# The last two chunks' second products: other banks, one half of 256 columns, one addition to the residual

**Trace summary.** How to read it: one execution, slowest core, us unless ns; L and a number is a source line. 1 busy time by engine, 2 the same in 40 slices (tenths; PEclk the granted TensorE clock), 3 DMA queues, 4 the chain that set the end, 5 groups by cost and what they waited for, 6 DMA issues and landing times. The chain is left out here.

```text
span 2385.2 us, 32275 instructions
## 1 busy us (share of the span) xinstructions
PE 2285.0 (96%) x11030; PEld 1922.5 (81%) x11030; DVE 1913.1 (80%) x2911; ACT 1610.0 (68%) x2621; POOL 1096.9 (46%) x814
## 2 busy tenths in 40 slices
PE   2799999999999999999999999978999999999997
PEld 1688888888888888888888888857888888888886
DVE  4677878777877778777787788457999999999997
ACT  5567557657657756756756754538888888888884
POOL 1242433433433334334333343235767767676763
PEclk9899999999999999999999999989999999999998
DMA  9669859858968957966966951211121212121211
GB/s 201 149 154 217 187 140 214 198 138 198 208 146 187 230 124 185 233 142 161 234 154 150 235 123 36 88 47 45 54 80 54 80 54 80 54 80 54 73 43 53
DMA packets 170661, 315.18 MB, mean 132 GB/s; under 512 B 30465, under 2 KB 81153, under 8 KB 163329
## 3 DMA queue, kind: packets, MB, share of 16 engines
q1 hardware_dynamic: 165888, 296.34, 52.4%
q10 hardware_dynamic: 4608, 16.78, 1.9%
HBM read 262.68 MB, written 50.33 MB: 131 GB/s over the span
## 5 line engine op out<-in xcount | busy, mean ns | idle before, releaser
L1044 PE MATMUL bank<-unit_hi,feat 128*128 128x512 f32 x4096 | 1021.5, 392 | 21.3 <-ACT unit_hi L571 16.8
L1044 PEld LDWEIGHTS bank<-unit_hi,feat 128*128 128x128 f32 x4096 | 770.4, 189 | 181.7 <-ACT unit_hi L571 17.8
L571 ACT CAST unit_hi<-at 128x1024 fp32r<-128x1024 f32 x512 | 535.1, 1048 | 391.7 <-PE bank L1054 390.8
L797 DVE TENSOR_TENSOR unit_lo<-at,unit_hi 128x1024 fp32r<-128x1024 f32 x368 | 484.6, 1326 | 233.3 <-ACT unit_hi L571 231.8
L702 POOL TENSOR_TENSOR unit_lo<-at,unit_hi 128x1024 fp32r<-128x1024 f32 x144 | 355.9, 2471 | 675.6 <-ACT unit_hi L571 675.6
L1054 PE MATMUL bank<-unit_lo,feat 128*128 128x512 f32 x2048 | 549.7, 390 | 2.9 <-DVE unit_lo L797 2.6
L1054 PEld LDWEIGHTS bank<-unit_lo,feat 128*128 128x128 f32 x2048 | 386.0, 189 | 84.5 <-DVE unit_lo L797 3.0
L1451 PE MATMUL bank<-w2s,s_hi 128*128 128x512 f32 x1024 | 365.8, 401 | 3.2 <-DVE out L1342 3.2
L1268 POOL TENSOR_TENSOR sum_sq<-sum_sq,sq 128x512 f32<-128x512 f32 x224 | 292.8, 1307 | 77.8 <-ACT sq L1234 36.7
L1453 PE MATMUL bank<-w2s,s_lo 128*128 128x256 f32 x1024 | 288.6, 282 | 0.0
L1245 ACT ACTIVATE hid<-bank,b_sb 128x512 f32<-128x512 f32 x256 | 176.0, 688 | 97.6 <-PE bank L1427 96.9
(11 more groups left out here) (97 smaller groups left out, 2639.8 us busy)
## 6 DMA issues: line engine op xcount, KB each, us to landing
sum_rows<-adj SPq DMA_DIRECT2D x404, 256.0 KB, 5.1
x_rows<-adj SPq DMA_DIRECT2D x152, 256.0 KB, 7.3
third<-adj SPq DMA_DIRECT2D x148, 256.0 KB, 6.9
feat_x<-x SPq DMA_DIRECT2D x256, 64.0 KB, 4.8
third<-x SPq DMA_DIRECT2D x512, 32.0 KB, 3.4
x_scratch<-x SPq DMA_DIRECT2D x32, 512.0 KB, 6.2
agg_scratch<-agg_rows ACTq DMA_DIRECT2D x32, 512.0 KB, 7.6
agg_raw<-agg_scratch SPq DMA_DIRECT2D x32, 512.0 KB, 4.2
```

What stands on the lines that cost most here:

```text
L571: act.copy(ring_view(unit_hi, b, c, u), at_unit(b, c, u)).then_inc(hi_ready, 1)
L797: dve.tensor_tensor(ring_view(unit_lo, b, c, u), at_unit(b, c, u), ring_view(unit_hi, b, c, u).bitcast(F32), ALU.subtract).then_inc(dve_lo, 1)
L1044: pe.matmul(outs[ob], feat[:, t, part_of, ob * P:(ob + 1) * P], hi[:, tt, :], start=(t == 0 and part_of == 0), stop=False)
```

**Starting point.**

| what | before |
|---|---|
| time, median of 3 | 2388.36 us |
| profiled execution: its own time | 2387.02 us |
| profiled execution: span in the trace | 2385.2 us |
| busy share PE / DVE / ACT / POOL | 96 / 80 / 68 / 46 % |
| granted TensorE clock, mean | 0.985 |
| PE busy and granted clock, 2341 to 2347 us | 3.02 of 6.00 us, 0.59 |
| PE busy and granted clock, 2347 to 2352.5 us | 5.50 of 5.50 us, 0.52 |
| PE busy and granted clock, 2352.5 to 2361 us | 8.50 of 8.50 us, 1.00 |

**Task.**

```python
agg = epsilon * x + adj @ x
h = agg @ W1 + b1                       # 256 -> 1024
h = silu(rmsnorm(h, rms_weight))        # over the 1024
out = h @ W2 + b2                       # 1024 -> 256, the "second dense product"
x = layernorm(x + out)
```

**Change tried.** The second products of chunks 30 and 31 are written by a new function, `last_products`, with three matmuls of 256 columns, all into the first half of a bank, so that VectorE adds once. Chunk 30 gets two free banks (tiles 0 and 1) and two of the usual ones (tiles 2 and 3); the row sums of chunk 31's squares come after its third block, and the spreading of chunk 31's rms factor between its two pairs of tiles. Chunk 31 takes tiles 0 to 2 block by block up to block 5, then finishes tile by tile. VectorE waits for a tile, not for the chunk.

```diff
--- before.py
+++ after.py
@@ -40,7 +40,6 @@
 DEG_EPS = 1e-5
 RMS_EPS = 1e-6
 FILL = 2
-TAIL_SPREAD = 0
 
 
 def build(nc, x, adj, w0, bias0, eps, w1, b1, rms_w, w2, b2, y):
@@ -1103,7 +1102,7 @@
         sq_ps = psum[6]
         r_ps = psum[7]
 
-        last_ps = [*h_ps, sq_ps, r_ps]
+        last_ps = [[*h_ps, o_ps[0], o_ps[1]], [o_ps[2], o_ps[3], sq_ps, r_ps]]
 
         b2_in = sem("b2_in")
         ones_set = sem("ones_set")
@@ -1123,6 +1122,7 @@
         shi_ready = sem("shi_ready")
         slo_ready = sem("slo_ready")
         w2_done = sem("w2_done")
+        tile_done = sem("tile_done")
         x1_biased = sem("x1_biased")
         half_added = sem("half_added")
         o_read = sem("o_read")
@@ -1151,7 +1151,8 @@
 
         def product_banks(m, o):
 
-            return last_ps if isinstance(m, int) and NJ * m + o == NC - 1 else o_ps
+            i = NJ * m + o
+            return last_ps[i - (NC - 2)] if i >= NC - 2 else o_ps
 
         def there(m, o, back):
 
@@ -1333,13 +1334,22 @@
                 n = (NJ * m + o) * TPC + t
                 v = out[:, o % 2, t, :]
                 bank = product_banks(m, o)[t]
+                i = NJ * m + o
                 if t == 0:
-                    dve.wait_ge(w2_done, (NJ * m + o + 1) * HK)
+                    if i < NC - 2:
+                        dve.wait_ge(w2_done, (i + 1) * HK)
                     wait(dve, out_stored[o % 2], used(m, o) * TPC * 16)
                 dve.wait_ge(x1_biased, n + 1)
-                dve.tensor_tensor(v, bank[:, 0:D], x1_in[:, o % 2, t, :], ALU.add).then_inc(half_added, 1)
-                dve.wait_ge(half_added, n + 1)
-                dve.tensor_tensor(v, v, bank[:, D:2 * D], ALU.add).then_inc(o_read, 1)
+                if i < NC - 2:
+                    dve.tensor_tensor(v, bank[:, 0:D], x1_in[:, o % 2, t, :], ALU.add).then_inc(half_added, 1)
+                    dve.wait_ge(half_added, n + 1)
+                    dve.tensor_tensor(v, v, bank[:, D:2 * D], ALU.add).then_inc(o_read, 1)
+                else:
+                    if i == NC - 2 and t == TPC - 1:
+                        dve.wait_ge(w2_done, (i + 1) * HK)
+                    else:
+                        dve.wait_ge(tile_done, (i - (NC - 2)) * (TPC - 1) + t + 1)
+                    dve.tensor_tensor(v, bank[:, 0:D], x1_in[:, o % 2, t, :], ALU.add).then_inc(o_read, 1)
                 dve.wait_ge(o_read, n + 1)
                 dve.bn_stats(bstats[:, t, :], v).then_inc(o_stats, 1)
                 dve.wait_ge(o_stats, n + 1)
@@ -1430,31 +1440,73 @@
                             sum_squares(m, o - 1)
                         if there(m, o, 1) and h == 5:
                             spread_rms(m, o - 1)
-                if there(m, o, 1) and not there(m, o, 0):
-                    sum_squares(m, o - 1)
-                if there(m, o, 2):
-                    banks = product_banks(m, o - 2)
-                    if isinstance(m, int) and i == 2:
+                if there(m, o, 2) and i < NC:
+                    if i == 2:
                         pe.wait_ge(w_ready, 2)
-                    if banks is last_ps:
-
-                        pe.wait_ge(h_ready, NC * HK)
-                        pe.wait_ge(mean_ready, NC)
-                        pe.wait_ge(z_ready, NC * HK)
                     for h in range(HK):
                         pe.wait_ge(slo_ready, (i - 2) * HK + h + 1)
                         for t in range(TPC):
-                            if h == 0 and banks is o_ps:
+                            if h == 0:
 
                                 wait(pe, o_read, (i - 3) * TPC + t + 1)
                             cols = slice(t * P, (t + 1) * P)
-                            pe.matmul(banks[t][:, :], s_hi[:, h, cols], w2s[:, h, :, :].rearrange("p s d -> p (s d)"),
+                            pe.matmul(o_ps[t][:, :], s_hi[:, h, cols], w2s[:, h, :, :].rearrange("p s d -> p (s d)"),
                                       start=(h == 0), stop=False)
-                            last = pe.matmul(banks[t][:, 0:D], s_lo[:, h, cols], w2s[:, h, 0, :],
+                            last = pe.matmul(o_ps[t][:, 0:D], s_lo[:, h, cols], w2s[:, h, 0, :],
                                              start=False, stop=(h == HK - 1))
                         last.then_inc(w2_done, 1)
-                        if h == TAIL_SPREAD and not there(m, o, 0) and there(m, o, 1):
-                            spread_rms(m, o - 1)
+                elif there(m, o, 2):
+                    last_products(m, o)
+
+            def product(banks, h, t):
+
+                cols = slice(t * P, (t + 1) * P)
+                for s in range(2):
+                    pe.matmul(banks[t][:, 0:D], s_hi[:, h, cols], w2s[:, h, s, :], start=(h == 0 and s == 0), stop=False)
+                return pe.matmul(banks[t][:, 0:D], s_lo[:, h, cols], w2s[:, h, 0, :], start=False, stop=(h == HK - 1))
+
+            def last_products(m, o):
+
+                i = NJ * m + o
+                banks = last_ps[i - NC]
+                if i == NC:
+                    pe.wait_ge(h_ready, NC * HK)
+                    for h in range(HK):
+                        pe.wait_ge(slo_ready, (i - 2) * HK + h + 1)
+                        for t in (0, 1):
+                            last = product(banks, h, t)
+                            if h == HK - 1:
+                                last.then_inc(tile_done, 1)
+                        if h == 2:
+                            sum_squares(m, o - 1)
+                    spread_rms(m, o - 1)
+                    for t in (2, 3):
+                        pe.wait_ge(o_read, (i - 3) * TPC + t - 1)
+                        last = product(banks, 0, t)
+                        if t == 3:
+                            last.then_inc(w2_done, 1)
+                    for h in range(1, HK):
+                        for t in (2, 3):
+                            last = product(banks, h, t)
+                            if h == HK - 1 and t == 2:
+                                last.then_inc(tile_done, 1)
+                        last.then_inc(w2_done, 1)
+                else:
+                    pe.wait_ge(o_read, (i - 3) * TPC)
+                    pe.wait_ge(mean_ready, NC)
+                    for h in range(HK - 2):
+                        pe.wait_ge(slo_ready, (i - 2) * HK + h + 1)
+                        for t in (0, 1, 2):
+                            product(banks, h, t)
+                    pe.wait_ge(slo_ready, (i - 1) * HK)
+                    for t in (0, 1, 2):
+                        for h in range(HK - 2, HK):
+                            last = product(banks, h, t)
+                        last.then_inc(tile_done, 1)
+                    pe.wait_ge(z_ready, NC * HK)
+                    for h in range(HK):
+                        last = product(banks, h, 3)
+                    last.then_inc(tile_done, 1)
 
             over_steps(pe, step)
 
```

**After the run.** New time over old: 0.9978, so close to no change.

The kernel now takes 2382.78 us (median of 17 runs, 2381.42 to 2384.10) against 2387.74 us before (17 runs, 2386.45 to 2389.61): a ratio of 0.9978, with a 95% interval of 0.9971 to 0.9985, about 5 us less. The profiled execution took 2381.47 us, its span is 2379.7 us (before 2387.02 and 2385.2).

What follows compares the result with a forecast made beforehand. The prediction took VectorE's list to set the end from 2340 us on. It summed 1.0 us from the earlier spread and 3.6 us from eight removed additions to 4.6 us, so 2383.8 us, range 2382.2 to 2385.4.

Steps and rivals of the forecast that it cites:

- VectorE, not TensorE, sets the end: From 2340 us on, VectorE's list sets the end of the kernel; TensorE finishes chunk 31 near 2366 us, ahead of VectorE.
- Three 256-column matmuls cost as much as one of 512 and one of 256: Chunk 30's product: sixteen groups of three at about 0.12 us each make 5.7 us, as many as the 512-plus-256 pairs.
- The feared 0.19 us per matmul: Reloading weights costs 0.19 us per 256-column matmul, chunk 31's product ends some 5 us late, about 2389 us; slower: chance 0.03.
- The earlier spread is worth 1.0 us: Chunk 31's scaling starts 2.1 us earlier; about 1.1 us is lost to chunk 29's outputs beside GpSimd's bias additions, leaving 1.0.
- Eight additions of 0.45 us are worth 3.6 us: One addition per tile, 0.42 us plus a 0.03 us gap, falls away eight times on VectorE's end chain: 3.6 us.
- TensorE matters only through the moment at which chunk 31's rms factor is spread: From 2340 us on, TensorE affects the end only through when it spreads this factor, after the change at about 2347.3 us.
- going tile by tile itself brings nothing: Chunk 31's product: TensorE finishes near 2366 us, ahead of VectorE, so finishing tile by tile gains nothing.
- the sum of 4.6: Total gain forecast at the kernel's end: 1.0 us from the earlier spread plus 3.6 us from the removed additions.
- 0.2%: Bound for the whole kernel's time: chances 0.44 faster by over 0.2%, 0.53 within 0.2%, 0.03 slower.

**Why the prediction was right, and where it was too simple.**

The main cause of the 5 us (2387.74 to 2382.78 us) is that VectorE, whose list sets the end of the kernel, does eight residual additions less, together with a TensorE that ends early enough for this to count. With the two additions put back and all else kept, the tail (from the first addition of chunk 29 to the end of the span, 38.91 us after the change) was 3.62 us longer than after the change and only 1.03 us shorter than before it.

**VectorE, not TensorE, sets the end.** Right for the kernel after. The new banks and the new order together take away TensorE's idle time and its half clock (granted clock 0.59 and then 0.52 before, 1.00 after, from 2341 to 2352.5 us), and TensorE ends 3.0 us ahead of VectorE. With the new banks and order alone the time did not measurably move: 2388.24 us against 2388.56, ratio 0.9997 (0.9988 to 1.0006). VectorE's chain holds waits for others: 0.59 us for ScalarE's last cast of chunk 31, and 1.42 us for GpSimd's layer norm factor in each of the last two chunks. Before the change TensorE was in the chain too: ScalarE's last two casts of chunk 31 waited 0.15 and 0.17 us for chunk 30's product, and VectorE waited for the last cast.

**Three 256-column matmuls cost as much as one of 512 and one of 256.** Right: 0.36 us for three, each with its own weights, against 0.35 us. The feared 0.19 us per matmul, the length of one weight load in the trace, did not come; at 0.12 us for a load and its matmul the loads overlap one another and the matmuls. The Trainium skill ("TensorE: Matmul & The Clock Gate", LDWEIGHTS) gives the nanoseconds of a load as its columns divided by 1.2, whatever the contraction, so by an estimate from it 128 columns take 107 ns. The trace agrees in so far as a load and a 256-column matmul need 0.12 us together; it lists the single load at 0.19 us.

**The earlier spread is worth 1.0 us: 2.1 gained, 1.1 lost beside GpSimd.** Right in all three numbers, the last of them in part by luck. VectorE's scaling of chunk 31 by its rms factor began 2.13 us earlier, chunk 29's four normalized outputs took 3.06 us instead of 1.94, and chunk 30's first addition began 1.07 us earlier. But the scaling right behind the outputs, that of block 2, began only 0.78 us earlier: besides the 1.12 us of longer outputs, about 0.2 us went because the outputs had to wait for GpSimd's layer norm factor, ready at 2348.13 us, when the two scalings ahead of them were done at 2348.04. The stretch from there to chunk 30's first addition became 0.29 us shorter (9.11 us instead of 9.40), as ScalarE no longer waited for TensorE, and this made up for it; the prediction had neither term. The larger loss is shown to be GpSimd's as well: with its four bias additions moved 4.6 us ahead, the four outputs took 1.39 us and the tail was another 1.72 us shorter. The Trainium skill ("SBUF — State Buffer", Who interferes with whom) says that a VectorE `tensor_scalar` in a mode that uses both port pairs and a GpSimd instruction hold off one another, and that a VectorE instruction with one SBUF input outside these modes is not touched. Here the trace agrees with the second: 0.42 us for an addition from a bank with or without GpSimd beside it. It fits the first, with 3.06 against 1.39 us for the outputs; that they run in such a mode is not shown.

**Eight additions of 0.45 us are worth 3.6 us.** The size was right (3.62 us, after the change against the same kernel with both additions put back). But the prediction added this term to the other as if each stood alone, and that does not hold: in the kernel before with the one addition as its only edit, the tail was 1.68 us shorter, and VectorE stood idle 1.64 us until TensorE had chunk 31 (times: ratio 0.9990, 0.9982 to 0.9999). Before, TensorE's end at 2372.1 us and VectorE's first addition of chunk 31 at 2372.45 us were nearly a tie, so half of the additions' worth waited for the new order of TensorE. Alone the two parts give 1.03 and 1.68 us, together 4.65.

**"TensorE matters only through the moment at which chunk 31's rms factor is spread", and "going tile by tile itself brings nothing".** The first of these failed; the second holds only as far as VectorE's waiting by tile goes, since TensorE is done with the whole of chunk 31 3.0 us before VectorE asks for it. The order of chunk 31's product, three tiles begun before the last scaling is done, is worth 1.8 us: with that product put back behind the scaling, block by block, TensorE idled 5.63 us, ran about 3.7 us at half clock and made VectorE wait 1.69 us; its tail was 1.77 us longer than after the change (time 2384.70 us, with an interval that overlaps that of the change). By an estimate the half clock is the whole loss: the product took 13.4 us, where 32 groups of three matmuls at 0.36 us make 11.5. The prediction checked that TensorE is early enough after the change, and did not ask what keeps it early.

The forecast of 2383.8 us is 1.0 us above the measured 2382.78; 0.6 us of this is the starting point, 2388.36 us from three runs against 2387.74 from 17. The traces' tails differ by 4.65 us, as the sum of 4.6 said; the medians differ by 4.96 us, with an interval of about 3.6 to 6.9, and single runs of one kernel differ by 3 us; the start of the second stage, ahead of all that the change touches, differs by up to 3.8 us between traces. Whether the gain passes 0.2%, to which the prediction gave 0.44, stays open: it is 0.22%, with an interval of 0.15 to 0.29%.

**What to carry to other kernels.**

When two engines end a stage nearly together, taking work from one of them is worth only the distance to the other; see what each would want if the other were free, before terms are added. An engine with slack may owe it to the order in which it works: the slack says that it can be delayed by so much, not that its order is free. And an operation that is moved earlier takes its price from its new neighbours: here 2.1 us of head start shrank to 0.8 us ahead of the next scaling, mostly because the outputs fell beside GpSimd's additions.

**What the runs showed of the hardware.**

Four VectorE outputs (`tensor_scalar`, 128x256, float32) take 1.39 us alone and 3.00 to 3.07 us beside GpSimd additions, while four such additions take 2.82 us beside VectorE's residual additions and statistics and 2.91 to 2.99 us beside the outputs: of the two, VectorE's outputs bear nearly the whole price. After an idle stretch of 5.63 us TensorE came back at 0.50 of its clock, that is at 1.2 GHz, for about 3.7 us, and then ran at 2.4 GHz.
